# Routing of three token chunks made beside the last attention tiles, another tile order, and one mask matmul for two query blocks

## The diff under test

The buffers of the routing (`stats`, `moments`, `xn`, `xnT`, `lg`, `rep`, `top`, `rw`) and the one-hot matrices `hot` now belong to a new class `Ahead`, made for the whole program. In the attention's last steps, chunks 0, 3 and 1 of the tokens get their layer norm, transposes, logits and largest 8; those buffers lie in the parts of `hot` that the last tiles don't use. The second experts' stage takes its chunks in the order 0, 3, 1, 2, begins at once with the high and low parts, and does the routing of its fourth chunk between its first products. The tile order changes so that the tiles of those chunks end earlier. In `scores`, one matmul writes the mask of both query blocks, where there were two, and the other matmuls of both blocks follow grouped by kind.

```diff
-ORDER = ((0, 0), (1, 0), (0, 1), (1, 7), (0, 2), (1, 6), (0, 3), (1, 5),
-         (0, 4), (1, 4), (0, 5), (1, 3), (0, 6), (1, 2), (0, 7), (1, 1))
+ORDER = ((0, 0), (1, 0), (0, 1), (1, 7), (0, 2), (0, 7), (0, 3), (1, 6),
+         (0, 4), (0, 6), (1, 4), (1, 5), (0, 5), (1, 3), (1, 2), (1, 1))
...
+class Ahead:
+    CHUNKS, DONE = (0, 3, 1, 2), 3
...
+        self.xn = self.spare(7, 0, 2048).rearrange("p (n d) -> p n d", d=D)
+        self.xnT = self.spare(6, 0, 2048)
+        self.lg, self.rep = (self.spare(5, 1024 * k, 1024 * k + 1024).rearrange("p (n e) -> p n e", e=EXPERTS) for k in range(2))
...
+    def root(self, act):
+        done = self.moments[:, 0:4 * self.DONE, :]
+        act.wait_ge(self.varied, self.DONE)
+        act.activation(done[:, :, 3], done[:, :, 2], ACT.Sqrt).then_inc(self.rooted, 1)
+        act.preload_act_table_set("natural_log_exp_and_others")
...
+    def tokens_turned(self, pe, o, c, ident):
+        pe.wait_ge(self.normed, c + 1)
+        for t in range(4):
+            last = pe.transpose(o[:, t * 128:(t + 1) * 128], self.xn[:, 4 * c + t, :], ident)
+        return last
+
+    def logits(self, pe, o, c):
+        for t in range(4 * c, 4 * c + 4):
+            last = pe.matmul(o[:, (t - 4 * c) * EXPERTS:(t - 4 * c + 1) * EXPERTS], self.xnT[:, t * 128:(t + 1) * 128],
+                             self.rw[:, :], start=True, stop=True)
+        return last
...
 # attention, ScalarE
+                    if i == NT - 3 and p == 4:
+                        ahead.root(act)
+                    if i == NT - 2 and p < Ahead.DONE:
+                        empty(("fT", p), ahead.xnT[:, p * 512:(p + 1) * 512], ring(("fT", p))[:, :])
+                    if i == NT - 2 and 1 <= p <= Ahead.DONE:
+                        c = p - 1
+                        empty(("fl", c), ahead.lg[:, 4 * c:4 * c + 4, :],
+                              ring(("fl", c))[:, 0:4 * EXPERTS].rearrange("p (t e) -> p t e", e=EXPERTS))
...
 # attention, VectorE
+                    if i == NT - 4 and p in (2, 3):
+                        c = p - 2
+                        dve.wait_ge(v_emptied, V_AT[("out", i - 1)] + 1)
+                        ln_statistics(dve, link, x, ahead.stats, ahead.moments, c, ahead.varied, Ahead.CHUNKS[c])
+                    if i == NT - 3 and p == 2:
+                        dve.wait_ge(v_emptied, V_AT[("out", i - 1)] + 1)
+                        ln_statistics(dve, link, x, ahead.stats, ahead.moments, 2, ahead.varied, Ahead.CHUNKS[2])
+                    if i == NT - 3 and p == 4:
+                        ahead.reciprocal(dve, link)
+                        ln_subtract(dve, x, ahead.xn, ahead.moments, 0, ahead.normed, Ahead.CHUNKS[0], 0)
+                    if i == NT - 2 and p < 2:
+                        ln_subtract(dve, x, ahead.xn, ahead.moments, p + 1, ahead.normed, Ahead.CHUNKS[p + 1], 0)
+                    if i == NT - 2 and p >= 2:
+                        c = p - 2
+                        dve.wait_ge(a_emptied, A_AT[("fl", c)] + 1)
+                        link(choose_top(dve, link, ahead.lg, ahead.top, ahead.rep, c))
...
 # attention, TensorE: scores
-                for k in range(2):
-                    blk_no = 2 * p + k
-                    q = QT[:, blk_no * BLK:(blk_no + 1) * BLK, :].rearrange("c t h -> c (t h)")
-                    if far:
-                        lo = 128 * tile + BLK * blk_no
-                        pe.matmul(o[:, k * w:(k + 1) * w], identb, smask[:, :], start=True, stop=False)
-                        pe.matmul(o[:, k * w:k * w + WIN], q, keyT[:, b, lo:lo + WIN], start=False, stop=False)
+                if far:
+                    pe.matmul(o[:, 0:2 * w].rearrange("p (k c) -> p k c", k=2), identb,
+                              smask[:, :].unsqueeze(1).broadcast_to([128, 2, w]), start=True, stop=False)
+                    for k in range(2):
+                        lo = 128 * tile + BLK * (2 * p + k)
+                        pe.matmul(o[:, k * w:k * w + WIN], block(k), keyT[:, b, lo:lo + WIN], start=False, stop=False)
+                    for k in range(2):
                         for g in range(4):
-                            at = (4 * blk_no + g) * 128
+                            at = (4 * (2 * p + k) + g) * 128
                             last = pe.matmul(o[32 * g:32 * g + 32, k * w + WIN:(k + 1) * w],
-                                             q[0:64, 32 * g:32 * g + 32], GT[:, at:at + 128],
-                                             start=False, stop=True)
+                                             block(k)[0:64, 32 * g:32 * g + 32], GT[:, at:at + 128],
+                                             start=False, stop=(k == 1))
...
 # attention, TensorE: the loop
+                    if i == NT - 2 and p < Ahead.DONE:
+                        ahead.tokens_turned(pe, ra(("fT", p)), p, ident).then_inc(a_filled, 1)
+                    if i == NT - 2 and 1 <= p <= Ahead.DONE:
+                        ahead.logits(pe, ra(("fl", p - 1), ("fT", p - 1)), p - 1).then_inc(a_filled, 1)
...
 # second experts, TensorE
+                pe.wait_ge(split_done, 2)
+                for c in range(2):
+                    pe.wait_ge(xT_split, c + 1)
+                    up_step(0, c, c, c)
+                turn(done)
+                pe.wait_ge(xT_split, 3)
+                up_step(0, 2, 2, 2)
+                logits(done)
+                pe.wait_ge(xT_split, 4)
+                up_step(0, 3, 3, 3)
+                for c in range(done):
+                    weights_turned(c)
+                pe.wait_ge(split_done, 6)
+                up_step(1, 0, 4, 4)
+                for c in range(done):
+                    first_mask(c)
+                up_step(1, 1, 5, 5)
+                pe.wait_ge(mask_made, 2)
+                down_step(0, 0, 0, 0, first=True, split=4)
+                down_step(0, 1, 1, 1, first=True)
+                weights_turned(done)
+                up_step(1, 2, 6, 6)
+                pe.wait_ge(mask_made, 3)
+                down_step(0, 2, 2, 2, first=True)
+                first_mask(done)
+                up_step(1, 3, 7, 7)
+                pe.wait_ge(mask_made, NC)
+                down_step(0, 3, 3, 3, first=True)
```

More of the change, by code:

```diff
@@ L20, with ln_statistics @@
 LOWEST = -3.0e38
-def ln_statistics(dve, link, x, stats, moments, g, varied):
+def ln_statistics(dve, link, x, stats, moments, g, varied, chunk=None):
+    off = 0 if chunk is None else 4 * chunk - 4 * g
     for t in range(4 * g, 4 * g + 4):
-        last = dve.bn_stats(stats[:, t, :], x[:, t, :])
+        last = dve.bn_stats(stats[:, t, :], x[:, t + off, :])
     link(last)
@@ L58, in ln_finish, with ln_subtract, ln_scale @@
     dve.scalar_tensor_tensor(four[:, :, 2], four[:, :, 0], -1.0, four[:, :, 4], ALU.mult, ALU.mult).then_inc(scaled, 1)
-def ln_subtract(dve, x, xn, moments, g, normed):
-    for t in range(4 * g + 2, 4 * g + 4):
-        last = dve.tensor_scalar(xn[:, t, :], x[:, t, :], moments[:, t, 0:1], moments[:, t, 4:5],
+def ln_subtract(dve, x, xn, moments, g, normed, chunk=None, first=2):
+    off = 0 if chunk is None else 4 * chunk - 4 * g
+    for t in range(4 * g + first, 4 * g + 4):
+        last = dve.tensor_scalar(xn[:, t, :], x[:, t + off, :], moments[:, t, 0:1], moments[:, t, 4:5],
                                  ALU.subtract, ALU.mult)
     last.then_inc(normed, 1)
-def ln_scale(act, x, xn, moments, g, scaled, normed, turn=None):
+def ln_scale(act, x, xn, moments, g, scaled, normed, turn=None, chunk=None):
+    off = 0 if chunk is None else 4 * chunk - 4 * g
     act.wait_ge(scaled, (g if turn is None else turn) + 1)
     for t in range(4 * g, 4 * g + 2):
-        last = act.activation(xn[:, t, :], x[:, t, :], ACT.Identity, scale=moments[:, t, 4:5], bias=moments[:, t, 2:3])
+        last = act.activation(xn[:, t, :], x[:, t + off, :], ACT.Identity, scale=moments[:, t, 4:5], bias=moments[:, t, 2:3])
     last.then_inc(normed, 1)
@@ L83, in awake, with choose_top, ffn_phase @@
                   start=True, stop=True)
-def ffn_phase(nc, tag, x, x_out, w, const, banks, source=None, target=None, setup=None):
+def choose_top(dve, link, lg, top, rep, c):
+    four = slice(4 * c, 4 * c + 4)
+    for t in range(4 * c, 4 * c + 4):
+        last = dve.max(top[:, t, :], lg[:, t, :])
+    link(last)
+    for t in range(4 * c, 4 * c + 4):
+        last = dve.match_replace(rep[:, t, :], top[:, t, :], lg[:, t, :], LOWEST)
+    link(last)
+    return dve.tensor_scalar(rep[:, four, :], rep[:, four, :], LOWEST, None, ALU.is_equal)
+def ffn_phase(nc, tag, x, x_out, w, const, banks, routed, source=None, target=None, setup=None, ahead=None):
     ctx = ExitStack()
@@ L96, in ffn_phase @@
     with ctx:
[L98 to L101, removed]
+        stats, moments, xn, xnT = routed.stats, routed.moments, routed.xn, routed.xnT
+        lg, rep, top, rw = routed.lg, routed.rep, routed.top, routed.rw
+        chunk_of = tuple(range(NC)) if ahead is None else ahead.CHUNKS
```

(209 more changed lines are left out.)

37 lines of the change are left out of this document (21 added, 16 removed).

## The program it belongs to

```python
def experts(h):                       # 64 experts, 8 of them count for each token
    logits = h @ router_w             # [tokens, 64]
    affinity = sigmoid(logits)
    top_scores, top_idx = top_k(affinity, 8)
    top_w = top_scores / (sum(top_scores) + 1e-09)
    router_mask = one_hot(top_idx) weighted by top_w
    shared = (silu(h @ sg) * (h @ su)) @ sd
    act = silu(h @ gate[e]) * (h @ up[e])            # for every expert e
    return shared + sum_e (act * router_mask[:, e]) @ down[e]

def attention(h):                     # 8 heads, 96 keys for each query
    I = index_scores(h)               # local window of 64 = inf, later keys = -inf
    idx = top_k(I, 96)
    key, value = projections of the 32 compressed numbers of the chosen keys
    scores = (q_c . key_c + q_r . key_r) * scale
    return softmax(scores) @ value @ W_out

x = x + 0.5 * experts(layernorm(x))
x = x + attention(layernorm(x))
x = x + 0.5 * experts(layernorm(x))
```

## Baseline

| | |
|---|---|
| measured, median of 3 runs | 1157.99 us (1157.25 to 1159.6) |
| profiled execution | 1157.91 us |
| its span | 1156.1 us |
| granted TensorE clock, mean | 0.970 |
| TensorE busy (PE) | 1089.8 us, 94% |
| VectorE busy (DVE) | 977.5 us, 85% |
| ScalarE busy (ACT) | 686.6 us, 59% |
| GpSimd busy (POOL) | 580.3 us, 50% |

### One profiled run, no edit

One profiled execution on the slowest core, in us unless ns is written; L12 is line 12 of the kernel. 1 busy time (PEld: TensorE's weight loads), 2 busy tenths in 40 slices (PEclk: granted clock), 3 DMA queues, 4 the chain that ended last, 5 costly groups with the idle time before them and its releaser, 6 DMA issues. The chain is left out here.

```text
span 1156.1 us, 26726 instructions
## 1 busy us (share of the span) xinstructions
PE 1089.8 (94%) x8654; PEld 881.0 (76%) x8654; DVE 977.5 (85%) x1896; ACT 686.6 (59%) x1773; POOL 580.3 (50%) x953
## 2 busy tenths in 40 slices
PE   5999999999877999999999999999868999999998
PEld 4788888888645678787888787888757888888886
DVE  7799999999877797989888889773177999999997
ACT  5555555555455666766667676766755555555554
POOL 4233334343136777877668686787542333332321
PEclk9999999999977899999999999999959999999999
DMA  2577676767412101020011111110005676767673
GB/s 58 106 148 154 142 156 138 160 137 161 93 30 62 41 20 60 23 60 23 24 42 41 41 42 41 42 39 7 2 19 105 143 157 140 158 139 161 136 159 86
DMA packets 83161, 101.11 MB, mean 87 GB/s; under 512 B 57280, under 2 KB 70784, under 8 KB 75136
## 3 DMA queue, kind: packets, MB, share of 16 engines
q1 hardware_dynamic: 82016, 99.41, 38.7%
q10 hardware_dynamic: 1056, 0.52, 0.2%
HBM read 97.40 MB, written 2.51 MB: 86 GB/s over the span
## 5 line engine op out<-in xcount | busy, mean ns | idle before, releaser
L364 ACT ACTIVATE silu_f<-bank 128x512 f32<-128x512 f32 x264 | 158.1, 599 | 247.3 <-PE bank L537 247.1
L254 POOL CAST whi_f<-raw_f 128x256 fp32r<-128x256 f32 (+1 forms) x132 | 77.8, 590 | 355.8 <-issue 267.3
L535 PE MATMUL bank<-xhi_f,whi_f 128*128 128x512 f32 x528 | 210.2, 398 | 5.2 <-DVE act_f L455 3.8
L537 PE MATMUL bank<-xhi_f,wlo_f 128*128 128x512 f32 x528 | 209.8, 397 | 0.0
L536 PE MATMUL bank<-xlo_f,whi_f 128*128 128x512 f32 x528 | 208.7, 395 | 0.0
L475 DVE TENSOR_TENSOR alo_f<-act_f,ahi_f 128x512 fp32r<-128x512 f32 x264 | 198.2, 751 | 0.4
L470 DVE TENSOR_TENSOR act_f<-gated_f,mask_f 128x512 f32<-128x512 f32 x256 | 182.3, 712 | 17.6 <-DVE gated_f L458 5.9
L458 DVE TENSOR_TENSOR gated_f<-silu_f,bank 128x512 f32<-128x512 f32 x256 | 174.6, 682 | 14.3 <-PE bank L537 10.7
L373 ACT ACTIVATE ahi_f<-act_f 128x512 fp32r<-128x512 f32 x264 | 165.0, 625 | 9.6 <-DVE act_f L455 5.7
L916 POOL TENSOR_TENSOR tmp<-G,trig 128x128 f32<-128x128 f32 x240 | 130.4, 572 | 4.8 <-DVE G L1292 4.6
L1386 PE MATMUL bank<-ctab,hot 128*128 128x128 f16 x2048 | 127.5, 220 | 4.9 <-DVE G L1292 4.6
(11 more groups left out here) (189 smaller groups left out, 1996.1 us busy)
## 6 DMA issues: line engine op xcount, KB each, us to landing
mask_f<-mask_dram_f SPq DMA_DIRECT2D x124, 512.0 KB, 5.6
idxb<-idx_dram SPq DMA_DIRECT2D x30, 512.0 KB, 3.7
raw_f<-n_ffn_expert_gate_k_dram SPq DMA_DIRECT2D x64, 64.0 KB, 5.8
raw_f<-in_ffn_expert_up_k_dram SPq DMA_DIRECT2D x64, 64.0 KB, 5.5
raw_f<-n_ffn_expert_down_k_dram SPq DMA_DIRECT2D x64, 64.0 KB, 5.1
cwin<-cpad SPq DMA_DIRECT2D x80, 16.0 KB, 2.1
mask_dram_f<-weightT_f SPq DMA_DIRECT2D x4, 256.0 KB, 3.1
out_dram<-xs SPq DMA_DIRECT2D x4, 256.0 KB, 2.7
```

The costliest lines, as they stand in the source:

```text
L364: act_e.activation(silu[m % 2][:, :], gate_ps[m % 2][:, :], ACT.Silu).then_inc(silu_done, 1)
L535: pe.matmul(out, whi[slot][:, i, :], hi, start=first, stop=False)
L537: return pe.matmul(out, wlo[slot][:, i, :], hi, start=False, stop=last)
```

## Forecast, written ahead of the run

The prediction took TensorE to bound the attention (busy 49.52 of 50 us) and the routing chain, with TensorE waiting, the head of the second experts. Sum: 1158 - 9 - 9 + 3 = 1143 us, range 1134 to 1153.

## Measured

Faster: a run takes 0.59% less time than it did.

With the change the kernel took 1151.95 us (median of 5 runs, 1150.14 to 1152.7) against 1159.41 us before (5 runs): a ratio of 0.9941, interval 0.993 to 0.9952. It is faster by 7.5 us by the medians (5.6 to 8.1 us by the interval), half of the 15 us that were forecast or a little less, and just inside the range's upper bound of 1153.

What follows compares the result with a forecast made beforehand.

Steps and rivals of the forecast that it cites:

- The scores: Attention scores: one wide mask matmul removes TensorE's weight-load waits, 0.2 us each of 60 times, 12.3 us; gain 9 us.
- the share of three quarters: Attention scores: as TensorE is the limit, three quarters of the 12.3 us of removed waits count, 9 us.
- The head of the second experts: Start of the second experts: three chunks routed before, unbroken matmuls start sooner, about 1.4 us moves behind; gain 9 us.
- The routing's cost in the attention: Last attention tiles: 24 small matmuls and transposes on TensorE, two table loads on ScalarE's chain, cost 3 us together.
- The new order: Attention tiles: the new order leaves the work the same, counted as zero with an uncertainty of 5 us.
- The feared way to a slower kernel: Attention: early large tiles make VectorE the limit, scores' gain vanishes, routing lengthens last tiles' latencies; 1163 us, chance of slower 0.06.

## Afterwards

### Why the prediction was half right, and where the other half went

**The main cause of the gain is the edit in the scores: one wide mask matmul for two query blocks, with their other matmuls grouped by kind.** Alone on the kernel before it gave 5.5 us (1158.26 to 1152.79 us); the whole change without it took 1158.62 us, the same as before. The routing ahead and the new order, which fill most of the diff, net about nothing without it and 2.0 to 2.6 us with it, from comparisons whose intervals overlap. No run separates the wide matmul from the grouping.

**The scores: forecast 9 us, measured 5.5 alone. This term was mis-sized.** The forecast read 12.3 us of waits of the weight load and took three quarters, because TensorE was 99% busy and so "the limit". The 12 us were real: with the scores' edit alone, TensorE's busy time in tiles 0 to 14 fell by 12.0 us. But its idle time rose by 7.9 us: the waits for GpSimd's scaling of the exponentials grew by 3.9 us and those for VectorE's addition to gathered keys by 4.3, so 4.1 us were left. The last tile gave 2.0 us more, of which about 1.3 go with a granted clock of 1.00 in place of 0.88. In this kernel TensorE, 96 to 99% busy, works round by round with three other engines, and in the round looked at in detail its wait for VectorE grew from 0.34 to 0.93 us when it became faster. The step that failed is the share of three quarters, for which no row spoke: a third came through in tiles 0 to 14. The share depends on what stands around it: taken out of the whole change, the same edit was worth 6.7 us by the medians and 7.8 against the runs of the kernel before beside each.

**The head of the second experts: forecast 9 us, measured 5.6 us.** The forecast said that with three chunks routed the unbroken matmuls would start 26 us after the stage's start instead of 36.6, and that 1.4 us would move behind that point. They started after 27.9 us. Before that TensorE waited 1.58 us for ScalarE, which did the fourth chunk's sigmoid between two results for TensorE, with a table load of 1.28 us ahead of each kind, and 1.89 us for VectorE, which did the fourth chunk's top 8 and sums ahead of the product that TensorE needed. Behind that point 3.0 us were lost and not 1.4. The work that moved there is what was forecast: 1.1 us for the fourth chunk's mask matmuls and 0.35 us for its transposes. The other 1.6 us or so are a stall, because its weights, made late, came back through DRAM as masks 2.89 us after VectorE wanted them. With these transposes put earlier the wait was gone (279.6 to 277.7 us for the rest, transposes included), but the head grew by 1.7 us, as they and 48 mask matmuls ran at half clock, so nothing measurable was won. The way of the mask through DRAM was left out of the forecast.

**The routing's cost in the attention: forecast 3 us, measured 3.8** (4.6 in tiles 0 to 14, with 0.8 given back by a last tile at a higher clock). The size was near, its place only partly. With the square root made from ln and exp, without the two table loads, the step from tile 13's scores to tile 14's took 26.4 us in place of 27.2, and the kernel 1149.79 us in place of 1150.97, which four runs each don't tell apart from nothing. Without the routing the step took 23.8 us. The larger part of the difference, by the trace, is that VectorE's queue has the wait for ScalarE's root and four subtractions ahead of the next tile's minimum, which comes 3.2 us later than without the routing. This part is read from the trace and not tested.

**The new order: forecast zero.** With the wide matmul, the order changed the time by 0.5 us (1152.79 to 1152.26 us), within the noise. The feared way to a slower kernel, with large tiles early making VectorE the limit, did not come about: VectorE's busy time in 600 to 650 us rose from 42.4 to 46.9, since other tiles stand there, but over tiles 0 to 14 it was 358.6 us with the new order and 358.2 with the old.

**The sum.** By the traces, each part taken on top of the one named before it: -6.0 (scores) + 1.2 (order: 0.8 less in tiles 0 to 14, 2.0 more in the last tile at a lower clock) + 3.8 (routing in the attention) - 5.6 (second experts) = -6.6 us; another 0.7 us is a difference ahead of the first scores. The spans differ by 7.4 us. The direction was right, and each of the two gains was forecast half as large again as it was.

### What to carry to other kernels

Removing gaps from the busiest engine is worth its full size only as far as the other engines keep up: look in the waits for what releases that engine at present. Here such waits were already there, and of 12 us a third came through in the stretch itself, and a bit under half in the time of the kernel, part of it by the clock. When a part of a chain is moved ahead, follow everything that hangs on the part left behind (here weights to DRAM and back as masks), and don't let an engine with an in-order queue wait for the moved part ahead of the work that the next tile needs. Try the small, independent piece of a large change by itself: here it was most of the gain.

### What the runs showed of the hardware

- A weight load of 128 bf16 rows right after matmuls of 64x32 fp32 tiles sat 0.2 us in "issue", 60 times, 12.3 us in all. A full load of fp32 weights after such tiles waited the same 0.20 us. With one group of small tiles in place of two in each pair of query blocks, and one mask load, the 60 waits were gone, and the pair took 1.24 us in place of 1.49. What held the load isn't shown.
- The last tile's time went with its clock, by about 2 us. TensorE is idle for 3.3 to 3.7 us of that tile, about a fifth. Where the granted clock stayed at 1.00 the tile took 17.0 us; at a mean of 0.89 it took 18.3 us, and at 0.80 19.1 us, with the same 195 matmuls. Why the clock differed isn't shown. These are the windows of the variant without table loads, of the whole change, and of the wide matmul with the order:

```profile
821.70:838.70 17.00, 13.39 (x195) 11.48 (x193) 3.32 (x9) 11.18 (x46) 3.52 (x4) 1.00 0.00 1
```

```profile
822.40:840.70 18.30, 14.64 (x195) 12.45 (x193) 3.38 (x10) 11.18 (x46) 3.52 (x4) 0.89 0.00 1
```

```profile
818.00:837.10 19.10, 15.79 (x195) 13.32 (x194) 3.37 (x10) 11.19 (x47) 3.52 (x4) 0.80 0.01 1
```

- Waits of 1.58 and 1.89 us at the head of the second experts were followed by half clock: TensorE was busy 0.95 of 3 us in 860 to 863 and 1.04 of 2 us in 863 to 865, and the granted clock was 0.50 from 865 to 867. The price of work at this place: 48 mask matmuls took 3.67 us where the clock was back at 0.93 from 867 on, and 4.51 us where it stayed at 0.50 to 871.
